# Three graphs in flight instead of two, with one pool of eight PSUM banks

## The diff under test

A third set of buffers is made (`U = 3`, lags 0 to 2, 18 turns). It lies in the space of the low weight halves (`late`). Each low half is now stored to DRAM (`low_d`) when GpSimd has split it, and all are loaded into `late` once the last graph of that buffer set (graph 13) is done; the tile loop waits for them. The eight PSUM banks form one pool: each step has a fixed bank number, and waits for that bank's last reader, whichever graph it was of. Each engine's list has a new order. GpSimd splits two weight parts per graph instead of three per two graphs, and the scatter of a graph's rows is issued in its own last turn. Loads of a graph wait for the graph three before it, and graph 0's x is loaded first of all. No arithmetic is changed.

```diff
-U = 2
-TURNS = B // U
+U = 3
+MS = (0, 2)
+LATE = 1
+LAST = [(B - 1 - u) // U + 1 for u in range(U)]
...
 CYCLE = {
     "tensor": order("""
-        0: xn0h0 xn0h1 1: outh1 0: sd0 1: xn2h0 xn2h1 wh0 0: row0 1: wh1 0: s0t0 s0t1 1: wh2 0: s0t2 s0t3 1: wh3 row1 s1t0
-        s1t1 s1t2 0: p0t0 1: s1t3 0: p0t1 attn0t0 p0t2 attn0t1 p0t3 attn0t2 attn0t3 1: p1t0 p1t1 attn1t0 p1t2 attn1t1 p1t3
-        attn1t2 0: xn1h0 xn1h1 1: attn1t3 0: logits0 1: xn3h0 0: z0 z1 z2 1: xn3h1 0: combh0 z3 1: logits1 0: combh1 outh0 1:
-        choice"""),
+        0: xn0h0 2: s1t0 s1t1 1: attn0t3 2: s1t2 s1t3 0: xn0h1 sd0 2: p1t0 p1t1 attn1t0 0: row0 2: p1t2 attn1t1 p1t3 attn1t2
+        0: s0t0 s0t1 1: xn1h0 xn1h1 2: attn1t3 1: logits0 z0 z1 z2 combh0 2: xn3h0 1: z3 2: xn3h1 0: s0t2 s0t3 1: combh1 outh0
+        2: logits1 1: outh1 0: p0t0 p0t1 2: choice 0: attn0t0 p0t2 1: xn2h0 0: attn0t1 1: xn2h1 wh0 wh1 wh2 0: p0t3 1: wh3 0:
+        attn0t2 1: row1"""),
     "vector": order("""
-        0: stats0 1: yh1 x2h0 x2h1 0: sd0 1: stats2 0: max0h0 max0h1 1: sd1 0: keep0t0 keep0t1 1: max1h0 0: keep0t2 keep0t3 1:
-        kth0 max1h1 kth1 keep1t0 keep1t1 0: elu0h0 1: keep1t2 0: stats1h0 1: keep1t3 0: elu0h1 stats1h1 xn1h0 xn1h1 xl1h0
-        xl1h1 1: elu1h0 0: logits0 1: elu1h1 0: top0 g0 g1 g2 1: stats3 0: g3 1: logits1 0: yh0 1: top1 slots"""),
+        0: stats0 2: max1h0 kth0 max1h1 kth1 keep1t0 keep1t1 0: sd0 2: keep1t2 keep1t3 1: stats1h0 elu0h1 stats1h1 xn1h0 xn1h1
+        xl1h0 xl1h1 0: max0h0 1: logits0 2: elu1h0 1: top0 g0 g1 2: elu1h1 1: g2 g3 0: max0h1 keep0t0 2: stats3 1: yh0 0:
+        keep0t1 2: logits1 0: keep0t2 1: yh1 x2h0 x2h1 2: top1 1: stats2 2: slots 0: keep0t3 elu0h0 1: sd1"""),
     "scalar": order("""
-        0: link xt0h0 xt0h1 1: yh1 xt2h0 0: xn0 row0 1: xt2h1 wh0 wh1 wh2 0: exp0t0 1: wh3 0: exp0t1 1: row1 0: exp0t2 exp0t3
-        pt0t0 pt0t1 attn0t0 pt0t2 attn0t1 1: exp1t0 exp1t1 0: pt0t3 1: exp1t2 pt1t0 exp1t3 0: attn0t2 attn0t3 1: pt1t1 attn1t0
-        pt1t2 attn1t1 pt1t3 0: xh1h0 xh1h1 1: attn1t2 attn1t3 0: top0 z0 z1 z2 1: xt3h0 xt3h1 0: z3 combh0 1: xn3 top1 0:
-        combh1 yh0 1: store"""),
+        1: attn0t2 0: link 2: exp1t0 exp1t1 0: xt0h0 xt0h1 xn0 1: attn0t3 2: exp1t2 pt1t0 exp1t3 pt1t1 attn1t0 pt1t2 0: row0
+        2: attn1t1 pt1t3 attn1t2 1: xh1h0 xh1h1 2: attn1t3 0: exp0t0 1: top0 z0 z1 z2 2: xt3h0 1: z3 2: xt3h1 1: combh0 0:
+        exp0t1 1: combh1 yh0 0: exp0t2 exp0t3 pt0t0 1: yh1 0: pt0t1 2: xn3 1: xt2h0 2: top1 store 0: attn0t0 pt0t2 1: xt2h1 0:
+        attn0t1 1: wh0 wh1 0: pt0t3 1: wh2 wh3 row1"""),
     "gpsimd": order("""
-        1: x2h0 x2h1 0: stats0 1: stats2 split2 0: send split0 stats1h0 stats1h1 1: stats3 0: split1"""),
+        0: stats0 1: split1 stats1h0 stats1h1 0: split0 2: stats3 1: x2h0 x2h1 stats2 2: send"""),
 }
 
 
-BANKS = ([(("xn", 0, h), h) for h in range(H)] + [(("sd",), 2), (("row", 0), 3)] + [(("s", 0, t), t) for t in range(T)]
...
+ATT = (("p", 0), ("p", 1), ("attn", 0), ("p", 2), ("attn", 1), ("p", 3), ("attn", 2), ("attn", 3))
+BANKS = ([("xn", 0, h) for h in range(H)] + [("sd",), ("row", 0)] + [("s", 0, t) for t in range(T)]
+         + [(k, 0, t) for k, t in ATT] + [("xn", 1, h) for h in range(H)]
+         + [("logits", 0)] + [("z", 0, 0), ("z", 0, 1), ("z", 1, 0), ("z", 1, 1), ("z", 2, 0), ("z", 2, 1), ("comb", 0), ("z", 3, 0), ("z", 3, 1), ("comb", 1)]
+         + [("out", h) for h in range(H)]
+         + [("xn", 2, h) for h in range(H)] + [("wh", t) for t in range(T)] + [("row", 1)] + [("s", 1, t) for t in range(T)]
+         + [(k, 1, t) for k, t in ATT] + [("xn", 3, h) for h in range(H)] + [("logits", 1)])
+BANK_NO = dict(zip(BANKS, map(int, """
+    1 3 3 2 3 5 6 0 2 6 7 1 5 4 5 0 0 4 6 4 0 3 1 0 6 3 6 7 4 7
+    1 6 6 2 0 6 2 3 7 4 5 6 7 2 1 7 5 7 2 7 2 4 3""".split())))
+HELD = {}
...
-        f1h, f1l = sb("f1h", [P, E1, KC, 2 * HID], F16), sb("f1l", [P, E1, KC, 2 * HID], F16)
-        f2h, f2l = sb("f2h", [P, E1, HC, D], F16), sb("f2l", [P, E1, HC, D], F16)
+        f1h, f2h = sb("f1h", [P, E1, KC, 2 * HID], F16), sb("f2h", [P, E1, HC, D], F16)
+        late = sb("late", [P, E1, 3 * HID, 2], F16)
+        f1l = late[:, :, :, :].rearrange("p e f two -> p (e f two)")[:, 0:E1 * KC * 2 * HID].rearrange("p (e k f) -> p e k f", e=E1, k=KC)
+        f2l = late[:, :, :, :].rearrange("p e f two -> p (e f two)")[:, E1 * KC * 2 * HID:].rearrange("p (e c d) -> p e c d", e=E1, c=HC)
         fb = sb("fb", [P, E1, 3 * HC])
-        wst = sb("wst", [P, 2 * HID])
+        late32 = late[:, :, :, :].rearrange("p e f two -> p (e f two)").bitcast(F32)
+        late_used = [0]
+
+        def slot_sb(name, u, dims, dt=F32):
+            if u != LATE:
+                return sb(f"{name}{u}", [P] + dims, dt)[tuple(slice(None) for _ in range(len(dims) + 1))]
+            n = math.prod(dims)
+            words = n // 2 if dt == BF16 else n
+            x = late32[:, late_used[0]:late_used[0] + words]
+            late_used[0] += words
+            if dt == BF16:
+                x = x.bitcast(BF16)
+            return x.rearrange("p (a b) -> p a b", a=dims[0]) if len(dims) == 2 else x
+        wst = slot_sb("wst", LATE, [2 * HID])
+        lst = slot_sb("lst", LATE, [2 * HID], BF16).bitcast(F16)
...
+        xin = [slot_sb("xin", u, [T, D]) for u in range(U)]
...
+        low_d = nc.dram_tensor("low_d", [3 * E1, P, 2 * HID], F16, kind="Internal").ap()
...
-        def take(eng, u, i, k, names, no, read):
-
-            n = [m for m, _ in names].index(k)
-            earlier = [m for m, b in names[:n] if b == no[k]]
-            s, per, v = read((earlier or [m for m, b in names if b == no[k]])[-1])
+        def take_stage(eng, u, i, k):
+
+            n = [m for m, _ in STAGED].index(k)
+            earlier = [m for m, b in STAGED[:n] if b == STAGE_NO[k]]
+            s, per, v = stage_read((earlier or [m for m, b in STAGED if b == STAGE_NO[k]])[-1])
             if earlier:
                 eng.wait_ge(s[u], at(i, per, v))
-            elif not isinstance(i, int) or i > 0:
+            elif i > 0:
                 eng.wait_ge(s[u], at(i, per, v - per))
 
         def bank_of(u, k):
-            return banks[u][BANK_NO[k]]
+            return bank8[BANK_NO[k]]
...
+            def load_graph(g):
+                u, i = g % U, g // U
+                if i:
+                    eng.wait_ge(s_used[u], at(i, 2 * T, USED_FIRST))
+                eng.dma_start(xin[u], x_v[g:g + 1].rearrange("b p t d -> p (b t) d")).then_inc(s_x[u], 16)
+                if g:
+                    eng.wait_ge(s_link[(g - 1) % U], (g - 1) // U + 1)
+                eng.dma_start(adj[:, :, :], adj_v[g:g + 1].rearrange("b p t d -> p (b t) d")).then_inc(s_adj[u], 16)
+
+            def load_late(n):
+
+                eng.wait_ge(s_wsp, n + 1)
+                e, k = n // 3, n % 3
+                w = f2_v[e:e + 1].rearrange("e p k f -> p (e k) f") if k == 2 else f1_v[e:e + 1, :, k, :].rearrange("e p f -> p (e f)")
+                eng.dma_start(wst[:, :].rearrange("p (k f) -> p k f", k=HC) if k == 2 else wst[:, :], w).then_inc(s_wst, 16)
+
+            eng.dma_start(xin[0], x_v[0:1].rearrange("b p t d -> p (b t) d")).then_inc(s_x[0], 16)
...
+            eng.dma_start(adj[:, :, :], adj_v[0:1].rearrange("b p t d -> p (b t) d")).then_inc(s_adj[0], 16)
+            load_late(0)
+            for g in range(1, B):
+                load_graph(g)
+                for n in (2 * g - 1, 2 * g):
+                    if n < 3 * E1:
+                        load_late(n)
+                    if n <= 3 * E1:
+                        eng.wait_ge(s_wsp, n + 1)
+                        eng.dma_start(low_d[n - 1], lst[:, :]).then_inc(s_lst, 16)
+
+            eng.wait_ge(s_scat[LATE], LAST[LATE] * 2 * T * 16)
+            eng.wait_ge(s_store[LATE], 16 + LAST[LATE] * 16)
+            eng.wait_ge(s_lst, 16 * 3 * E1)
+            low = low_d.rearrange("(e k) p f -> e k p f", k=3)
+            for e in range(E1):
+                eng.dma_start(f1l[:, e, :, :], low[e, 0:2].rearrange("k p f -> p k f")).then_inc(s_low, 16)
+                eng.dma_start(f2l[:, e, :, :].rearrange("p c d -> p (c d)"), low[e, 2]).then_inc(s_low, 16)
...
+                    if n:
+                        eng.wait_ge(s_lst, 16 * n)
+                    eng.tensor_tensor(lst[:, :], w, hi, ALU.subtract).then_inc(s_wsp, 1)
...
+                    split(2 * (i * U + u) + int(name[-1]))
+                elif name == "send":
+
+                    eng.wait_ge(s_slot[u], at(i, 1, 1))
+                    eng.wait_ge(s_xn3[u], at(i, T, T))
                     for k in range(2):
...
                 def bank_for(k):
-                    take(eng, u, i, k, BANKS, BANK_NO, bank_read)
+                    if BANK_NO[k] in HELD:
+                        eng.wait_ge(*HELD[BANK_NO[k]])
+                    s, per, v = bank_read(k)
+                    HELD[BANK_NO[k]] = s[u], at(i, per, v)
                     return bank_of(u, k)
...
```

(130 more changed lines are left out.)

## What the kernel has to compute

```python
x = x + _L0_gnn_ref(_layernorm(x), adj, W, a1, a2)      # masked softmax over neighbours, elu
x = x + _L0_ffn_ref(_layernorm(x), ...)                 # 4 dense experts, top-2 gates, RMS norm
x = x + _L1_gnn_ref(_layernorm(x), adj, W, a)           # softmax, only the 16 largest kept, elu
x = x + _L1_ffn_ref(_layernorm(x), ...)                 # 8 experts, top-2 routing:
    # a = silu(x @ fc1_w[e].T ...) * (x @ fc1_w[e].T ...);  y = a @ fc2_w[e].T
```

## Baseline

| what | value |
|---|---|
| time, median of 3 runs | 1914.42 us (1912.4 to 1915.29) |
| profiled execution: its own time / its span | 1912.93 us / 1911.1 us |
| busy over the span: TensorE (PE) / VectorE (DVE) / ScalarE (ACT) / GpSimd (POOL) | 88% / 71% / 59% / 32% |
| first expert matmul of a graph (line 771), eight graphs in a row | from 644.89 to 1147.89 us: 503.0 us for 7 graphs, 71.9 us each |
| last graph: adjacency copied (line 555) / last row scatter landed | 1097.8 us / 1234.5 us |
| first matmul of the second stage's tile loop (line 838) | 1252.9 us |
| second stage, window 1300 to 1900 us: PE busy, granted clock | 597.88 of 600 us, 1.00 |

### One profiled run, no edit

One profiled execution on the slowest core, in us unless ns is written; L12 is line 12 of the kernel. 1 busy time (PEld: TensorE's weight loads), 2 busy tenths in 40 slices (PEclk: granted clock), 3 DMA queues, 4 the chain that ended last, 5 costly groups with the idle time before them and its releaser, 6 DMA issues.

```text
span 1911.1 us, 37517 instructions
## 1 busy us (share of the span) xinstructions
PE 1672.7 (88%) x10779; PEld 1199.2 (63%) x10797; DVE 1363.7 (71%) x4268; ACT 1127.2 (59%) x2442; POOL 605.2 (32%) x645
## 2 busy tenths in 40 slices
PE   3789989889989989989989886379999999999998
PEld 2455555555554554654555553268888888888886
DVE  2487887887887887887887886446666666666665
ACT  1365655665665665665665564246666666666665
POOL 1124133134134134133133131413333333333333
PEclk9888988988988988988988988689999999999999
DMA  4012112112112112112112000233333333343333
GB/s 140 23 34 69 39 61 69 41 60 68 37 64 68 39 62 67 39 63 68 38 63 69 29 28 12 97 63 56 63 59 56 62 61 56 62 60 57 62 59 58
DMA packets 85152, 108.81 MB, mean 57 GB/s; under 512 B 9024, under 2 KB 70336, under 8 KB 85062
## 3 DMA queue, kind: packets, MB, share of 16 engines
q0 software_dynamic: 27136, 36.81, 11.5%
q1 hardware_dynamic: 49478, 62.51, 11.2%
q10 hardware_dynamic: 8448, 8.39, 1.3%
HBM read 60.33 MB, written 47.35 MB: 56 GB/s over the span
## 4 chain that ended last, share of the span: by engine, by line
PE 63%; DVE 23%; ACT 4%; issue 4%; POOL 3%; DMA 2%; SPq 1%; POOLq 0%; ACTq 0%; DVEq 0%
PE bank L838 18%; PE bank L856 10%; PE bank L771 9%; PE bank L733 4%; PE bank L751 4%; PE bank L686 3%; DVE S L1042 2%; PE bank L727 2%; DVE stats L935 2%; PE bank L768 2%; DVE stage L1040 2%; PE bank L726 2%; DVE xr L1058 2%; PE bank L815 2%; PE bank L741 2%
## 5 line engine op out<-in xcount | busy, mean ns | idle before, releaser
L838 PE MATMUL bank<-xt,f1h 128*128 128x256 f16 x2304 | 383.7, 274 | 1.6 <-DVE xt L1200 1.6
L532 POOL DMA_INDIRECT out<-whx,tsel x144 | 224.4, 1558 | 447.9 <-ACT whx L651 351.4
L838 PE MATMUL bank<-xt,f1l 128*128 128x256 f16 x1152 | 315.2, 274 | 0.0
L751 PE MATMUL bank<-whx,S 128*128 128x256 f32 x1024 | 266.5, 407 | 40.4 <-ACT S L592 40.4
L751 PEld LDWEIGHTS bank<-whx,S 128*128 128x128 f32 x1024 | 200.5, 206 | 77.9 <-ACT S L592 50.3
L1213 DVE SCALAR_TENSOR_TENSOR S<-S 128x256 f32<-128x256 f32 x288 | 122.5, 425 | 171.2 <-ACT S L635 166.6
L838 PEld LDWEIGHTS bank<-xt,f1h 128*128 x2304 | 226.2, 98 | 28.8 <-issue 2.0
L856 PE MATMUL bank<-f2h,xn 128*128 x1152 | 213.7, 274 | 0.0
L634 ACT ACTIVATE S<-bank,bsel 128x256 f32<-128x256 f32 x288 | 136.2, 473 | 89.2 <-PE bank L838 84.1
L771 PE MATMUL bank<-ewh,S 128*128 128x512 f16 x512 | 176.0, 385 | 0.0
L856 PE MATMUL bank<-f2l,xn 128*128 x576 | 157.0, 273 | 0.0
(11 more groups left out here) (217 smaller groups left out, 3610.6 us busy)
## 6 DMA issues: line engine op xcount, KB each, us to landing
pay<-rows SPq DMA_DIRECT2D x74, 265.0 KB, 2.8
adj<-in_adj SPq DMA_DIRECT2D x16, 1024.0 KB, 5.3
wst<-in_f SPq DMA_DIRECT2D x24, 512.0 KB, 3.7
xin<-in_x SPq DMA_DIRECT2D x16, 512.0 KB, 4.4
out<-xr ACTq DMA_DIRECT2D x16, 512.0 KB, 3.1
out<-whx,tsel POOLq DMA_INDIRECT x144, 3.8
rows<-xin SPq DMA_DIRECT2D x8, 265.0 KB, 2.9
rows<-pay,slot POOLq DMA_INDIRECT x128, 2.7
```

Of the source, the lines that this page charges most:

```text
L532: eng.indirect_dma_start(out, bass.IndirectOffsetOnAxis(tsel[:, q, s:s + 1], 0), ys[q][:, s, :], None, compute_op=ALU.add).then_inc(s_add, 16)
L751: ins = eng.matmul(o[:, 0:D], PT[u][:, t, m, :], val[:, m, :], start=(m == 0), stop=(m == T - 1))
L838: ins = eng.matmul(pmm[c][:, half * SLOTS:(half + 1) * SLOTS], w[:, bass.ds(e, 1), k, f:f + P].rearrange("p e f -> p (e f)"), gxh[v][:, s, ...
```

## On the chip

Faster: a run takes 5.6% less time than it did.

The changed kernel takes 1807.68 us (median of 3 runs, 1805.85 to 1808.42) against 1914.42 us before: a ratio of 0.9442 (95% interval 0.9421 to 0.9464), 106.7 us less. Its profiled span is 1803.7 us against 1911.1 us.

A forecast was written before the change was run, and what follows sets the result against it. It took TensorE and VectorE waiting on each other to bound the first stage: 15 x 71.7 + 101 = 1177 us before, 14 x 65 + 193 = 1103 after, 74 us less, second stage unchanged; 1840 us predicted, range 1800 to 1885.

The forecast's parts named there:

- a third graph in flight: First stage: two graphs leave TensorE and VectorE waiting on each other; another graph fills the waits; 74 us less in all.
- The turn: First stage, time per graph: from about 71.7 us to 65, above a floor of TensorE's 63.2 and VectorE's 58 us.
- The clock: TensorE in the first stage: closing its gaps should raise its 0.88 clock and shorten some matmuls; no time given.
- Fill and drain: Ends of the first stage: four partial turns at 48 us each, 193 us, against two taking about 101 us before.
- the 1177 us of the prediction: First stage before the change: 15 full turns of 71.7 us plus about 101 us for two partial ones.
- The weights through DRAM: Low halves, 6.3 MB: stored under running graphs, loaded again in about 27 us after graph 13, off the path.
- The way to the other side: First stage: shared banks and in-order lists tie three graphs together, turn stays 71.7 us, kernel 1934 us; no separate chance.

## Review

### Why the prediction was right, and where a term of it was off

The prediction said 1840 us (1800 to 1885); measured were 1807.68 us, 106.7 us less than before where 74 were forecast.

**Main cause: a third graph in flight.** The prediction said that the two engines with the most work wait on each other since two graphs offer too few independent steps, and that a third fills these waits. The runs bear it out. With the third buffer set, the earlier loads and the moved weights in place, but the old order with two graphs in flight and the old banks, the kernel took 1907.7 us, against 1807.7 us with three. So 100 of the 107 us are the third graph together with the lists that bring it in, and the rest brings 6 us by itself. The third graph cannot be had without new lists; new lists for two graphs were not tried, so how much a better order alone would give is not shown. VectorE's wait for the score matmuls fell from 9.6 us in two graphs to 0.4 us, and was 7.3 us with two graphs in flight and the third buffer set.

**The turn.** The prediction took 65 us from TensorE's 63.2 us at the old clock and VectorE's 58 us, with neither quite full. Measured were 64.8 us in the middle of the stage and 64.4 us on average, from 71.7 us. The number held, in part by luck, as two errors cancel: TensorE's busy time fell by 4.6 us, to 58.6 us, where the sum kept 63.2, and its idle time is 6.2 us, where the sum left about 2. The turn alternates between a long stretch on TensorE and a VectorE stretch of 14.5 us (the second attention's 16 largest), which TensorE cannot fill. Leaving out the four match-replace operations per graph, with their loads, in that VectorE stretch (3.1 us; the 16 largest are then not rightly chosen) made the kernel 34.8 us faster, 2.2 us per graph.

**The clock.** The prediction said that closing the gaps should also shorten some matmuls. It did: the granted clock of a turn rose from 0.88 to 0.92, and about 320 matmuls took 58.6 instead of 63.2 us. Rows show only the two levels behind such a mean: 1.00, which is 2.4 GHz, and 0.50, which is 1.2 GHz. In windows cut where the clock changes, TensorE is busy at 0.50 for 14.4 us of a turn before (573 to 1004 us) and for 7.5 us after (467 to 791 us). Half of the difference, 3.4 us a turn, is an estimate of what the faster clock took off the matmuls, out of the 4.6 us; how much longer the turn of 64.4 us would be without it was not tried. The clock did not bring the gain by itself. Filler matmuls in the kernel before raised its clock to 0.92 and the kernel took 1934.3 us, the 5.7 us of filler per graph included; the old order with the third buffer set had 0.93 in its middle and turns of 71.8 us. But it can take back a gain: with 3.4 us per graph of matmuls left out of the changed kernel, TensorE ran into a wait of 2.1 to 2.5 us, the 5 us behind it had a clock of 0.56 in one turn, and the kernel took 1832.5 us instead of 1807.7. The Trainium skill, "TensorE: Matmul & The Clock Gate", Part 1, says that the array's clock is held down by default and released by activity. The trace agrees: in the changed kernel the clock is 1.00 while TensorE works from 596 to 631 us with hardly a break, and 0.50 from 641 to 651 us, from behind the first of its two waits in the VectorE stretch to behind the second.

**Fill and drain: the term that was mis-sized.** The prediction added 193 us for the four partial turns at the two ends, two thirds of a full turn for each, against 101 us for the two partial turns before. On the same count (the last row scatter is issued at 1125.8 instead of 1231.8 us, so the stage is 106 us shorter than the 1177 us of the prediction, of which 14 turns of 64.4 us take 902 us) the four took about 169 us. That is 24 us less; the turns, 14 times 0.6 us, give the other 8 us of the difference between the 74 us forecast and these 106 us. The 48 us were two thirds of the old turn of 71.7 us (four times 48 is 192, not 193). Two thirds of the forecast turn of 65 us are 43 us, or 173 us for the four, 4 us from what was measured: most of the miss is the length that the fraction was taken of. A count from graph to graph would have avoided it: 15 full periods lie between a graph's first expert matmul and the last graph's in both kernels. The parts outside them hardly changed, +5.5 us ahead and -3.2 us behind. The last graph's way from its first expert matmul to its last row scatter is no longer with three graphs in flight than with two: 81.1 us (1044.7 to 1125.8) against 84.0 us (1147.8 to 1231.8).

**The weights through DRAM.** The prediction called the stores and the 6.3 MB loaded again hidden. They are: the loads begin at 1026 us (the DMA engines move 258 GB/s from 1020 to 1040 us), the tile loop's matmuls begin at 1146.6 us, and the second stage is 1.1 us shorter. The kernel with two graphs in flight and the third buffer set carries the same stores and loads and is still 6 us faster than the kernel before.

**The way to the other side** (one pool of banks ties the graphs together and the turn stays at 71.7 us) did not come. With two graphs in flight the pool changed nothing (1907.8 against 1907.7 us), and with three and other bank numbers the kernel took 1812.1 us.

### What to carry to other kernels

When each of two in-order engines is idle for a tenth or a fifth of every period and each waits for the other, look for one more independent item to put in flight before shortening any operation. Price it by the period alone, from one item's landmark to the next, and check the two ends apart. After the change, ask again what sets the period: here a cut on the busiest engine made the kernel slower and a cut on the second busiest made it faster.

### What the runs showed of the hardware that was not expected

A GpSimd operation that reads SBUF held up VectorE operations with two SBUF inputs. In the changed kernel GpSimd's subtraction for the low half runs from 643.23 to 645.35 us:

```profile
643.23 2.12 POOL L507 TENSOR_TENSOR late<-late,f1h 128x1024 f16<-128x1024 f32 x1
```

and the VectorE operation that starts 0.06 us later takes 2.61 us, where its like takes 0.68 us later in the same turn and 0.67 us once the splits are over:

```profile
643.29 2.61 DVE L1062 SCALAR_TENSOR_TENSOR stage<-stage,S 128x512 f32<-128x512 f32 x1
...
646.61 0.68 DVE L1062 SCALAR_TENSOR_TENSOR stage<-stage,S 128x512 f32<-128x512 f32 x1
...
899.15 0.67 DVE L1062 SCALAR_TENSOR_TENSOR stage<-stage,S 128x512 f32<-128x512 f32 x1
```

This is the largest of ten such meetings in the changed kernel. In the other nine the VectorE operation starts 1.16 or 1.17 us behind the start of GpSimd's subtraction and takes 1.50 or 1.51 us. In all ten it ends 0.54 to 0.56 us behind the end of the subtraction, whatever its start. The 54 operations of this line that meet no split take 0.67 to 0.69 us. So a meeting cost the VectorE stretch 0.8 us in nine turns, and 1.9 us in this one of 65.2 us. The Trainium skill, "SBUF — State Buffer", "Who interferes with whom", says that a VectorE instruction with two SBUF inputs contends with a GpSimd instruction that reads SBUF. The trace agrees, with 1.50 or 2.61 against 0.67 us. Moving the splits out of that stretch was not tried.

The other surprise is that less work on TensorE can cost time through its clock: 25 us more for 55 us of matmuls less. Two neighbouring turns of that kernel, with the same work on every engine and the same wait of 2.10 us, took 68.0 us at a clock of 0.85 and 65.4 us at 0.90. Behind the splits its turns were 62.3 to 63.7 us, no longer than the 62.1 to 64.8 us of the changed kernel there. What the splits have to do with how long the clock stays low was not taken apart.
